# In three of four batches GpSimd applies the third norm and forms the rows' places

## The chip, the cores and the metric

The kernel runs on one core of a Trainium2 chip. The metric is the device time of one execution in microseconds. The core has five engines that run side by side and meet at semaphores: TensorE (PE in the profile, with PEld for its weight loads), VectorE (DVE), ScalarE (ACT), GpSimd (POOL) and SyncE (SP, which here only issues transfers). GpSimd also issues transfers, the indirect ones.

## The reference, cut to what matters

One decoder block over x of shape (4, 512, 128): a gated Toeplitz mixer, a cross attention with ReLU features (16 heads), and a mixture of 8 experts of which each row takes the best 2. Every part is applied to the layer norm of x, and its result is added to x. The change concerns the norm ahead of the experts and the routing.

```python
x = x + _L0_attn_ref(_layernorm(x), ...)            # mixer
x = x + _L0_xattn_ref(_layernorm(x), ctx_1024, ...) # attention, 16 heads
x = x + _L0_ffn_ref(_layernorm(x), ...)             # experts

def _layernorm(x, axis=-1, eps=1e-05):
    m = jnp.mean(x, axis=axis, keepdims=True)
    v = jnp.var(x, axis=axis, keepdims=True)
    return (x - m) / jnp.sqrt(v + eps)

# in _L0_ffn_ref
logits = xf @ router_w.T
routing = jax.nn.softmax(logits, axis=-1)
top_w, top_i = lax.top_k(routing, K)                # K = 2 of E = 8
top_w = top_w / jnp.sum(top_w, axis=-1, keepdims=True)
# ... every expert's silu(g) * u, w_down, weighted by top_w and summed
```

## The kernel before

The 2,048 rows are handled as 4 batches of 512 rows, each in 4 tiles of 128 rows by 128 columns (`X[:, TPB * m + t, :]`). Below, batches are counted 0 to 3. The program has three stages: the mixer (until about 88 us), attention (until about 209 us), and the experts.

Attention runs batch after batch, 16 heads each. For a head, TensorE forms the features (L246 to L248) and, three heads later, the numerators (L1151, `num`), ScalarE makes `q`, and VectorE's `weighted_sum` takes a reciprocal (L885) and four updates of `X` (L889). While batch n is in attention, batch m = n - 1 is routed beside it. For each engine the place of a routing step is written out by hand, by the head k behind which it stands in that engine's program; each engine runs its program strictly in order.

For batch m the routing runs so:

- VectorE, ahead of head 0: `third_moments` (L895, L898), mean and variance of the 4 tiles.
- GpSimd, `third_norm`: `var_eps` (L498), then a wait for `sent` (the scatters of batch m - 1 have landed, so that `rows` may be overwritten), then `rstd` by a power (L503), then the target numbers into `rows` (L504).
- VectorE, behind head 1 (`DVE_NORM`): its own `third_norm`, four instructions (L903) that write the normed tiles into `rows` and count `y3_done`.
- TensorE, behind the numerators of head 3 of the batch in attention (`PE_Y3` = 6): `turn_rows`, four transposes of `rows` (L1017), which wait for `y3_done`; ScalarE copies them to `y3T` and copies `rows` a second time; TensorE forms the logits one head later (L1163).
- VectorE, behind heads 3 to 7 (`DVE_ROUTE`): softmax, the two best, `chosen`, `taken`, the weights. TensorE, behind its step 10, waits for `taken` and counts ranks with matmuls (L1170 to L1178).
- VectorE, behind head 7: `slots` and `places` (L955 to L962): `slot_e` = rank plus base, `slot_k` = that times `chosen`, a sum over the experts into `slot_f`, `base` plus the batch's totals, and `slot_i` as integers.
- GpSimd, `scatter` (L518): 8 indirect transfers that write the batch's rows to `dispatched` at `slot_i`. They wait for `route`, which every VectorE step of the routing counts.

Batch 3 is routed beside the first expert blocks. In batch 2's turn VectorE also builds the table of expert blocks, from head 8 on (L837 and following), out of `base`. SP waits for the first part of that table and for the scatters of batches 0 to 2 (L362), and then loads block after block: 128 rows of `dispatched` (`xb`, L368) and an expert's weights (L372). TensorE transposes a block (L1218) and multiplies (L1226, L1236), and GpSimd sends the result (L538).

Of the kernel before, what the change touches and what calls it, by code (L numbers as in the profile page):

```python
# [16 lines left out]
ALU = mybir.AluOpType  # L17
ACT = mybir.ActivationFunctionType
AX = mybir.AxisListType

P = 128
# [35 lines left out]
def decoder_kernel(nc, x, ctxT, wuv, bu, bv, woaT, bo, coef, wk, wv, wq, wo, projT, router, wgu, wd,  # L57
                   out, xs, ys):
    with ExitStack() as ctx:
# [208 lines left out]
        PE_MIXER, PE_Y2, ACT_Y2, DVE_Y2, POOL_LN2 = 1, 6, 6, 3, 2  # L268
        POOL_NORM = 3
        SCATTER = (13, 13, 14, 15)  # L270
        DVE_NORM = 1
        DVE_ROUTE = (3, 4, 4, 4, 5, 5, 5, 6, 7, 7)
        ACT_Y3 = 6
        ACT_EXP = 8
        PE_Y3, PE_LOGITS, PE_RANKS = 6, 7, 10
        ROUTE_STEPS = 24
        TAKEN_STEP = 16
        FILLS = 3 * 16
        ROWS_EARLY, WORDS_EARLY, ROWS_LATE, WORDS_LATE = 21, 24, 50, 53
# [16 lines left out]
        def wait_alone(eng, semaphore, value):  # L296

            eng.wait_ge(semaphore, value)
            if not isinstance(value, int):
                eng.sem_inc(waits_passed, 1)  # L300
# [92 lines left out]
        def _(pool):  # L393
# [101 lines left out]
            def third_norm(m):  # L495

                wait_alone(pool, ln3_moments, m * TPB + TPB)
                g.tensor_scalar(var_eps[:, :], moments_b[:, :, 1], LN_EPS, None, ALU.add).then_inc(ln3_step, 1)  # L498

                if not isinstance(m, int) or m > 0:  # L500
                    wait_alone(pool, sent, m * 16 * TOPK * TPB)
                pool.wait_ge(ln3_step, m * 2 + 1)
                g.tensor_tensor(rstd[:, :], var_eps[:, :], p_mhalf[:, 0:TPB], ALU.pow).then_inc(ln3_step, 1)  # L503
                g.tensor_copy(rows[:, :, :, P].bitcast(I32),  # L504
                              batch4(dest, m).rearrange("p a k t -> p (a k) t")).then_inc(dest_done, 1)

            def batch4(t, m):
                return t[:, m:m + 1, :, :] if isinstance(m, int) else t[:, bass.ds(m, 1), :, :]

            def scatter(m, t):  # L510

                if t == 0:
                    pool.wait_ge(dest_done, m + 1)
                    pool.sem_inc(waits_passed, 1)
                    wait_alone(pool, y3_twice, m + 1)
                    wait_alone(pool, route, m * ROUTE_STEPS + ROUTE_STEPS + 1)
                for k in range(TOPK):
                    g.indirect_dma_start(  # L518
                        out=xs, out_offset=bass.IndirectOffsetOnAxis(ap=slot_i[:, t, k:k + 1], axis=0),
                        in_=rows[:, k, t, :], in_offset=None).then_inc(sent, 16)  # L520

            def attention(n, m):
                for k in range(H):
                    if m is None and k == POOL_LN2:
                        ln2(NB - 1)
                    if m is not None and k == POOL_NORM:
                        third_norm(m)
                    for t in range(TPB):
                        if m is not None and k == SCATTER[t]:
                            scatter(m, t)  # L530
# [147 lines left out]
        def _(dve):  # L678
# [130 lines left out]
            def over(ap, dim, shape):  # L809
                return ap.unsqueeze(dim).broadcast_to(shape)  # L810
# [95 lines left out]
            def routing(m):  # L906
# [10 lines left out]

                def softmax_start():
                    dve.wait_ge(logits_full, m + 1)
                    step(lambda: v.tensor_reduce(l_max[:, :], logits, AX.X, ALU.max), False)  # L920
                    step(lambda: v.tensor_tensor(l_sub[:, :, :], logits, over(l_max[:, :], 2, e3), ALU.subtract))

                def softmax_sum():
# [34 lines left out]
                def places():  # L958

                    step(lambda: v.tensor_reduce(slot_f[:, :, :], slot_k[:, :, :, :], AX.X, ALU.add))  # L960
                    step(lambda: v.tensor_tensor(base[:, :], base[:, :], total, ALU.add), False)
                    step(lambda: v.tensor_copy(slot_i[:, :, :], slot_f[:, :, :]))  # L962
                    assert count[0] == ROUTE_STEPS, count[0]
                return [softmax_start, softmax_sum, softmax_end, top, top_index, choose, take, weights, slots, places]

            def attention(n, m):
                if m is not None:
                    third_moments(m)
                    steps = list(zip(DVE_ROUTE, routing(m), strict=True))
                for k in range(H):  # L970
                    if m is None and k == 0:
                        residual(NB - 1)
                    weighted_sum(n, k)
                    if m is None and k == 0:
                        second_norm(NB - 1)
                    if m is None and k == DVE_Y2:
                        y2T_low(NB - 1)
                    if m is not None:
                        if k == DVE_NORM:
                            third_norm(m)  # L980
                        for at, step in steps:
                            if at == k:
                                step()
                        if n == NB - 1 and k >= H // 2:
                            i = 4 * (k - H // 2)
                            table_steps(0, EARLY, i, i + 4)
# [313 lines left out]
```

## Time and profile before

| | us |
|---|---|
| median of 3 runs | 303.09 |
| lowest, highest | 300.99, 303.63 |
| the profiled execution's own time | 302.12 |
| its span, first to last instruction | 300.3 |

| engine | busy us | share of the span |
|---|---|---|
| TensorE (PE) | 257.6 | 86% |
| VectorE (DVE) | 191.6 | 64% |
| ScalarE (ACT) | 169.0 | 56% |
| GpSimd (POOL) | 134.4 | 45% |

A row of a timeline names start, duration, engine, line, operation, result and operands, count, and in brackets the idle time ahead of it with what ended it. Rows of one kind that stand together are merged, so a row with x4 spans four instructions.

### The profile page before, as it was taken

What the parts mean: (1) busy time and instruction counts of PE and PEld (TensorE: products, weight loads), DVE (VectorE), ACT (ScalarE), POOL (GpSimd) and SP (SyncE); (2) the same over time, 40 slices, a digit from 0 to 9 for tenths busy, and PEclk for the clock granted to TensorE, in tenths of its full rate; (3) what the DMA queues carried; (4) which work ended last, traced back from release to release, by engine and by line L of the source; (5) the groups of instructions that cost most, each with busy time, mean ns of one, the idle gap of its engine ahead of it and who ended that gap; (6) DMA issues with size and microseconds to landing.
All of it is one profiled execution on the core that took longest, in us unless ns stands there. A gap on an engine that the chain in (4) does not pass through costs nothing.

```text
span 300.3 us, 5874 instructions
## 1 busy us (share of the span) xinstructions
PE 257.6 (86%) x1700; PEld 217.3 (72%) x1700; DVE 191.6 (64%) x731; ACT 169.0 (56%) x347; POOL 134.4 (45%) x193
## 2 busy tenths in 40 slices
PE   7979995999989999989998999865888989787800
PEld 4638683686779999968896998744878989687800
DVE  5755735658669888899879897999286222121206
ACT  2556462464688777757775777640374665454500
POOL 4659999991101001007400740171147777663610
PEclk9999998999999999999999999995599999999975
DMA  7999999910003000001000100012578888776448
GB/s 209 300 210 182 183 189 185 182 21 0 2 11 130 2 2 1 1 2 44 27 3 0 46 28 1 2 53 76 174 198 224 224 228 241 205 211 185 131 144 276
DMA packets 38448, 34.06 MB, mean 113 GB/s; under 512 B 3582, under 2 KB 31235, under 8 KB 38289
## 3 DMA queue, kind: packets, MB, share of 16 engines
q1 hardware_dynamic: 35312, 28.96, 42.9%
q0 software_dynamic: 2272, 4.24, 4.0%
q10 hardware_dynamic: 832, 0.49, 0.6%
q8 instruction: 15, 0.25, 0.4%
q14 instruction: 17, 0.13, 0.2%
HBM read 19.80 MB, written 14.32 MB: 114 GB/s over the span
## 4 chain that ended last, share of the span: by engine, by line
PE 49%; DVE 21%; POOL 13%; DMA 7%; issue 6%; SPq 2%; ACT 1%; ACTq 0%; DVEq 0%; POOLq 0%
PE num L1151 13%; PE bank L1226 7%; DVE X L889 7%; DMA xb<-dispatched 4%; PE num L1236 3%; PE bank L246 3%; PE bank L248 3%; PE bank L247 3%; PE bank L1114 2%; PE num L1092 2%; PE bank L1017 2%; POOL xn L480 2%; POOL X L468 2%; PE bank L1056 2%; DVE X L1008 2%
## 5 line engine op out<-in xcount | busy, mean ns | idle before, releaser
L1151 PEld LDWEIGHTS num<-kvw_sb,q 128*128 128x128 f32 x512 | 66.9, 194 | 14.8 <-ACT q L555 6.6
L889 DVE SCALAR_TENSOR_TENSOR X<-num,rden,X 128x128 f32<-128x128 f32 x256 | 72.1, 344 | 6.6
L1151 PE MATMUL num<-kvw_sb,q 128*128 128x130 f32 x512 | 70.4, 282 | 5.2 <-DVE X L889 5.2
L518 POOL DMA_INDIRECT dispatched<-rows,slot_i x32 | 31.3, 979 | 56.6 <-DVE slot_i L962 48.1
L638 ACT ACTIVATE relu_z<-bank 128x512 f32<-128x512 f32 x64 | 38.1, 596 | 24.6 <-PE bank L248 24.2
L538 POOL DMA_INDIRECT expert_out<-yo,xb x39 | 38.1, 976 | 26.4 <-ACT yo L668 15.6
L996 DVE TENSOR_TENSOR hid<-bank,silu_g 128x256 f32<-128x256 f32 x39 | 16.5, 423 | 43.6 <-ACT silu_g L664 43.6
L1226 PE MATMUL bank<-xT,wgu_sb 128*128 128x128 f32 x312 | 43.3, 284 | 1.1 <-issue 1.1
L555 ACT ACTIVATE q<-relu_z 128x512 f32<-128x512 f32 x64 | 40.4, 632 | 5.9 <-PE num L1151 0.4
L1226 PEld LDWEIGHTS bank<-xT,wgu_sb 128*128 128x128 f32 x312 | 39.6, 199 | 1.3 <-issue 1.3
L246 PE MATMUL bank<-y2T_hi,feat_hi 128*128 128x512 f32 x64 | 30.4, 475 | 0.1
L664 ACT ACTIVATE silu_g<-bank 128x256 f32<-128x256 f32 x39 | 14.9, 383 | 21.0 <-PE bank L1226 20.5
L1236 PE MATMUL num<-wd_sb,hid 128*128 x156 | 25.2, 285 | 1.5 <-ACT yo L668 0.6
L248 PE MATMUL bank<-y2T_hi,feat_lo 128*128 128x512 f32 x64 | 25.4, 397 | 0.0
L247 PE MATMUL bank<-y2T_lo,feat_hi 128*128 128x512 f32 x64 | 25.1, 393 | 0.0
L1236 PEld LDWEIGHTS num<-wd_sb,hid 128*128 128x128 f32 x156 | 21.0, 195 | 2.4 <-issue 2.3
L762 DVE TENSOR_SCALAR kp<-num 77x512 f32<-77x512 f32 x16 | 10.9, 682 | 17.0 <-PE num L248 17.0
L1218 PE MATMUL num<-ident,xb 128*128 128x128 f32 x39 | 11.9, 305 | 9.5 <-DMA xb<-dispatched 8.2
L555 ACT ACTIVATE vw<-num 77x512 f32<-77x512 f32 x16 | 9.5, 594 | 18.2 <-PE num L248 14.8
L555 ACT ACTIVATE xT<-num 128x128 f32<-128x128 f32 x39 | 10.6, 271 | 15.9 <-PE num L1218 15.8
L1092 PEld LDWEIGHTS num<-vw,kp 77*128 77x128 f32 x128 | 16.8, 190 | 3.2 <-issue 1.9
L668 ACT ACTIVATE yo<-num,xb 128x128 f32<-128x128 f32 x39 | 14.3, 367 | 6.3 <-PE num L1236 4.0
(182 smaller groups left out, 421.7 us busy)
## 6 DMA issues: line engine op xcount, KB each, us to landing
wgu_sb<-in_wgu SPq DMA_DIRECT2D x39, 256.0 KB, 3.1
dispatched<-pad_row SPq DMA_DIRECT2D x3, 2795.0 KB, 36.2
xb<-dispatched SPq DMA_DIRECT2D x39, 65.0 KB, 2.9
y_back<-expert_out SPq DMA_DIRECT2D x4, 512.0 KB, 4.9
wd_sb<-in_wd SPq DMA_DIRECT2D x1, 1024.0 KB, 4.8
out<-X SPq DMA_DIRECT2D x4, 256.0 KB, 2.4
X<-in_x SPq DMA_DIRECT2D x3, 256.0 KB, 6.7
expert_out<-yo,xb POOLq DMA_INDIRECT x39, 3.5
```

The costliest lines, as they stand in the source:

```text
L246: nc.tensor.matmul(ps, a_hi, b_hi, start=start, stop=False)
L247: nc.tensor.matmul(ps, a_hi, b_lo, start=False, stop=False)
L248: return nc.tensor.matmul(ps, a_lo, b_hi, start=False, stop=stop)
L518: g.indirect_dma_start(out=xs, out_offset=bass.IndirectOffsetOnAxis(ap=slot_i[:, t, k:k + 1], axis=0), in_=rows[:, k, t, :], in_offset=Non ...
L538: g.indirect_dma_start(out=ys, out_offset=bass.IndirectOffsetOnAxis(ap=xb[:, s % XRING, P:P + 1].bitcast(I32), axis=0), in_=yo[:, s % XRIN ...
L555: return a.activation(dst, src, ACT.Copy, **kw)
L638: a.activation(relu_z[:, k % 2, :], z_bank[k % 2], ACT.Relu).then_inc(relu_done, 1)
L889: v.scalar_tensor_tensor(tile_of(n, t), banks[:, t // 2, t % 2, 0:P], rden[:, h % 2, t:t + 1], tile_of(n, t), ALU.mult, ALU.add).then_inc( ...
L1092: last = nc.tensor.matmul(ks_bank[u % 2][:, HA * i:HA * (i + 1)], kp[:, (u // 2) % 2, M * h:M * (h + 1)], vw[:, (u // 2) % 2, h, :], start ...
L1151: nc.tensor.matmul(num[:, 2 * (h % 2) + t // 2, HA * (t % 2):HA * (t % 2 + 1)], q[:, h % 4, part], kvw_h, start=True, stop=True).then_inc( ...
L1226: last = nc.tensor.matmul(gu_bank[j % 2][:, part], wgu_sb[:, s % WRING, part], xT[:, j % 2, :], start=True, stop=True)
L1236: last = nc.tensor.matmul(dn_bank[j % 2][:, 0:P], hid[:, j % 2, part], one_expert(wd_sb[:, bass.ds(e, 1), part]), start=c == 0, stop=c == 1)
```

## The change

In batches 0 to 2, GpSimd's `third_norm` also writes the four normed tiles (`rows`), which VectorE did behind head 1. VectorE keeps `slot_e` and `base`; GpSimd's new `place` does the multiplication with `chosen`, the sum over 8 experts as three additions, and the cast to `slot_i`, each step behind the one before it by a wait on `route`. Batch 3 is handled as before. VectorE's first softmax step now waits on `route`, which holds the places of the batch before.

```diff
--- before.py
+++ after.py
@@ -268,12 +268,11 @@
         PE_MIXER, PE_Y2, ACT_Y2, DVE_Y2, POOL_LN2 = 1, 6, 6, 3, 2
         POOL_NORM = 3
         SCATTER = (13, 13, 14, 15)
-        DVE_NORM = 1
-        DVE_ROUTE = (3, 4, 4, 4, 5, 5, 5, 6, 7, 7)
+        DVE_ROUTE = (3, 4, 4, 4, 5, 5, 5, 6, 7)
         ACT_Y3 = 6
         ACT_EXP = 8
         PE_Y3, PE_LOGITS, PE_RANKS = 6, 7, 10
-        ROUTE_STEPS = 24
+        ROUTE_STEPS, LAST_STEPS = 26, 24
         TAKEN_STEP = 16
         FILLS = 3 * 16
         ROWS_EARLY, WORDS_EARLY, ROWS_LATE, WORDS_LATE = 21, 24, 50, 53
@@ -501,8 +500,26 @@
                     wait_alone(pool, sent, m * 16 * TOPK * TPB)
                 pool.wait_ge(ln3_step, m * 2 + 1)
                 g.tensor_tensor(rstd[:, :], var_eps[:, :], p_mhalf[:, 0:TPB], ALU.pow).then_inc(ln3_step, 1)
+                if m < NB - 1:
+                    pool.wait_ge(ln3_step, m * 2 + 2)
+                    for t in range(TPB):
+                        g.tensor_scalar(rows[:, 0, t, 0:P], X[:, TPB * m + t, :], moments_b[:, t, 0:1], rstd[:, t:t + 1],
+                                        ALU.subtract, ALU.mult).then_inc(y3_done, 1)
                 g.tensor_copy(rows[:, :, :, P].bitcast(I32),
                               batch4(dest, m).rearrange("p a k t -> p (a k) t")).then_inc(dest_done, 1)
+
+            def place(m):
+                ke = [P, TPB, TOPK, E]
+                steps = [
+                    lambda: g.tensor_tensor(slot_k[:, :, :, :], chosen[:, :, :, :], slot_e[:, :, :].unsqueeze(2).broadcast_to(ke), ALU.mult),
+                    lambda: g.tensor_tensor(slot_k[:, :, :, 0:4], slot_k[:, :, :, 0:4], slot_k[:, :, :, 4:8], ALU.add),
+                    lambda: g.tensor_tensor(slot_k[:, :, :, 0:2], slot_k[:, :, :, 0:2], slot_k[:, :, :, 2:4], ALU.add),
+                    lambda: g.tensor_tensor(slot_f[:, :, :], slot_k[:, :, :, 0], slot_k[:, :, :, 1], ALU.add),
+                    lambda: g.tensor_copy(slot_i[:, :, :], slot_f[:, :, :]),
+                ]
+                for i, step in enumerate(steps):
+                    pool.wait_ge(route, m * ROUTE_STEPS + 21 + i + 1)
+                    step().then_inc(route, 1)
 
             def batch4(t, m):
                 return t[:, m:m + 1, :, :] if isinstance(m, int) else t[:, bass.ds(m, 1), :, :]
@@ -513,7 +530,7 @@
                     pool.wait_ge(dest_done, m + 1)
                     pool.sem_inc(waits_passed, 1)
                     wait_alone(pool, y3_twice, m + 1)
-                    wait_alone(pool, route, m * ROUTE_STEPS + ROUTE_STEPS + 1)
+                    wait_alone(pool, route, m * ROUTE_STEPS + (ROUTE_STEPS if m < NB - 1 else LAST_STEPS) + 1)
                 for k in range(TOPK):
                     g.indirect_dma_start(
                         out=xs, out_offset=bass.IndirectOffsetOnAxis(ap=slot_i[:, t, k:k + 1], axis=0),
@@ -525,6 +542,7 @@
                         ln2(NB - 1)
                     if m is not None and k == POOL_NORM:
                         third_norm(m)
+                        place(m)
                     for t in range(TPB):
                         if m is not None and k == SCATTER[t]:
                             scatter(m, t)
@@ -917,7 +935,7 @@
 
                 def softmax_start():
                     dve.wait_ge(logits_full, m + 1)
-                    step(lambda: v.tensor_reduce(l_max[:, :], logits, AX.X, ALU.max), False)
+                    step(lambda: v.tensor_reduce(l_max[:, :], logits, AX.X, ALU.max))
                     step(lambda: v.tensor_tensor(l_sub[:, :, :], logits, over(l_max[:, :], 2, e3), ALU.subtract))
 
                 def softmax_sum():
@@ -960,7 +978,15 @@
                     step(lambda: v.tensor_reduce(slot_f[:, :, :], slot_k[:, :, :, :], AX.X, ALU.add))
                     step(lambda: v.tensor_tensor(base[:, :], base[:, :], total, ALU.add), False)
                     step(lambda: v.tensor_copy(slot_i[:, :, :], slot_f[:, :, :]))
-                    assert count[0] == ROUTE_STEPS, count[0]
+                    assert count[0] == LAST_STEPS, count[0]
+
+                def early_slots():
+                    dve.wait_ge(rank_full, m + 1)
+                    step(lambda: v.tensor_tensor(slot_e[:, :, :], rank, over(base[:, :], 1, e3), ALU.add), False)
+                    step(lambda: v.tensor_tensor(base[:, :], base[:, :], total, ALU.add))
+                    assert count[0] == ROUTE_STEPS - 5
+                if m < NB - 1:
+                    return [softmax_start, softmax_sum, softmax_end, top, top_index, choose, take, weights, early_slots]
                 return [softmax_start, softmax_sum, softmax_end, top, top_index, choose, take, weights, slots, places]
 
             def attention(n, m):
@@ -976,8 +1002,6 @@
                     if m is None and k == DVE_Y2:
                         y2T_low(NB - 1)
                     if m is not None:
-                        if k == DVE_NORM:
-                            third_norm(m)
                         for at, step in steps:
                             if at == k:
                                 step()
```

On GpSimd, the place is the routing of batch 0: `rstd` is the power, `dest` the table of target numbers. Before:

```order
L498 TENSOR_SCALAR var_eps<-moments_b 128x4
L503 TENSOR_TENSOR rstd<-var_eps,p_mhalf 128x4
L504 COPY rows<-dest 128x8
L518 DMA dispatched<-rows,slot_i 16512x130 x8
L498 TENSOR_SCALAR var_eps<-moments_b 128x4
```

Of the change, at the same place:

```order
L497 TENSOR_SCALAR var_eps<-moments_b 128x4
L502 TENSOR_TENSOR rstd<-var_eps,p_mhalf 128x4
L506 TENSOR_SCALAR rows<-X,moments_b,rstd 128x128 x4
L508 COPY rows<-dest 128x8
L514 TENSOR_TENSOR slot_k<-chosen,slot_e 128x64
L515 TENSOR_TENSOR slot_k<-slot_k 128x8x4
L516 TENSOR_TENSOR slot_k<-slot_k 128x8x2
L517 TENSOR_TENSOR slot_f<-slot_k 128x8
L518 CAST slot_i<-slot_f 128x8
L535 DMA dispatched<-rows,slot_i 16512x130 x8
L497 TENSOR_SCALAR var_eps<-moments_b 128x4
```

Four norm instructions and five small ones now stand between the power and the scatters, and so ahead of the next batch's `var_eps`.

On VectorE, the first place is the beginning of batch 1's turn in attention, where batch 0 is routed: the moments, heads 0 and 1, then head 2. Before:

```order
L898 BN_AGGR moments_b<-stats 128x2 x4
L885 RECIPROCAL rden<-num 128x4
L889 SCALAR_TENSOR_TENSOR X<-num,rden,X 128x128 x4
L885 RECIPROCAL rden<-num 128x4
L889 SCALAR_TENSOR_TENSOR X<-num,rden,X 128x128 x4
L903 TENSOR_SCALAR rows<-X,moments_b,rstd 128x128 x4
L885 RECIPROCAL rden<-num 128x4
```

Of the change:

```order
L916 BN_AGGR moments_b<-stats 128x2 x4
L903 RECIPROCAL rden<-num 128x4
L907 SCALAR_TENSOR_TENSOR X<-num,rden,X 128x128 x4
L903 RECIPROCAL rden<-num 128x4
L907 SCALAR_TENSOR_TENSOR X<-num,rden,X 128x128 x4
L903 RECIPROCAL rden<-num 128x4
```

The four writes of `rows` are gone, and head 2 follows head 1 at once.

The second place on VectorE is behind head 7 of the same turn. Before:

```order
L889 SCALAR_TENSOR_TENSOR X<-num,rden,X 128x128 x4
L955 TENSOR_TENSOR slot_e<-bank,base 128x32
L956 TENSOR_TENSOR slot_k<-chosen,slot_e 128x64
L960 TENSOR_REDUCE slot_f<-slot_k 128x8
L961 TENSOR_TENSOR base<-base,bank 128x8
L962 CAST slot_i<-slot_f 128x8
L885 RECIPROCAL rden<-num 128x4
```

Of the change:

```order
L907 SCALAR_TENSOR_TENSOR X<-num,rden,X 128x128 x4
L985 TENSOR_TENSOR slot_e<-bank,base 128x32
L986 TENSOR_TENSOR base<-base,bank 128x8
L903 RECIPROCAL rden<-num 128x4
L907 SCALAR_TENSOR_TENSOR X<-num,rden,X 128x128 x4
```

Three of five instructions are gone between heads 7 and 8.

## Rows read from the trace of the kernel before

**Rows 1.** The page's chain that ended last, its shares by engine.

```profile
PE 49%; DVE 21%; POOL 13%; DMA 7%; issue 6%; SPq 2%; ACT 1%; ACTq 0%; DVEq 0%; POOLq 0%
```

**Rows 2.** Timeline of VectorE, batch 1 in attention, batch 0 routed.

```profile
120.58 1.11 DVE L903 TENSOR_SCALAR rows<-X,moments_b,rstd 128x128 f32<-128x128 f32 x4
...
124.81 0.19 DVE L920 TENSOR_REDUCE l_max<-bank 128x4 f32<-128x32 f32 x1 [0.48 <-PE bank L1163]
...
133.58 0.18 DVE L955 TENSOR_TENSOR slot_e<-bank,base 128x32 f32<-128x32 f32 x1
133.80 0.22 DVE L956 TENSOR_TENSOR slot_k<-chosen,slot_e 128x64 f32<-128x64 f32 x1
...
134.19 0.15 DVE L961 TENSOR_TENSOR base<-base,bank 128x8 f32<-128x8 f32 x1
134.38 0.17 DVE L962 CAST slot_i<-slot_f 128x8 int32<-128x8 f32 x1
134.46 0.18 DVE L885 RECIPROCAL rden<-num 128x4 f32<-128x4 f32 x1
```

**Rows 3.** Timeline of TensorE: the transposes of batches 0 to 2, and two waits.

```profile
121.74 0.66 PE L1017 MATMUL bank<-ident,rows 128*128 128x128 f32 x4
...
135.50 1.14 PE L1151 MATMUL num<-kvw_sb,q 128*128 128x130 f32 x8 [0.37 <-DVE X L889]
...
151.07 0.66 PE L1017 MATMUL bank<-ident,rows 128*128 128x128 f32 x4
...
180.42 0.66 PE L1017 MATMUL bank<-ident,rows 128*128 128x128 f32 x4
...
211.00 0.48 PE L1218 MATMUL num<-ident,xb 128*128 128x128 f32 x1 [2.03 <-DMA xb<-dispatched]
```

**Rows 4.** Timeline of GpSimd in attention: powers, first and last scatters.

```profile
118.44 1.04 POOL L503 TENSOR_TENSOR rstd<-var_eps,p_mhalf 128x4 f32<-128x4 f32 x1
...
135.50 1.25 POOL L518 DMA_INDIRECT dispatched<-rows,slot_i  x1 [15.86 <-DVE slot_i L962]
...
144.61 0.96 POOL L518 DMA_INDIRECT dispatched<-rows,slot_i  x1 [0.30 <-issue]
...
147.84 1.05 POOL L503 TENSOR_TENSOR rstd<-var_eps,p_mhalf 128x4 f32<-128x4 f32 x1
...
173.70 0.95 POOL L518 DMA_INDIRECT dispatched<-rows,slot_i  x1 [0.30 <-issue]
...
177.20 1.05 POOL L503 TENSOR_TENSOR rstd<-var_eps,p_mhalf 128x4 f32<-128x4 f32 x1
...
203.12 0.96 POOL L518 DMA_INDIRECT dispatched<-rows,slot_i  x1 [0.30 <-issue]
```

**Rows 5.** Timeline of GpSimd in the mixer stage: small and larger elementwise work.

```profile
12.23 0.20 POOL L439 TENSOR_TENSOR ln<-ln 128x4 f32<-128x4 f32 x1
12.52 0.23 POOL L440 TENSOR_SCALAR ln<-ln 128x4 f32<-128x4 f32 x1
...
44.96 1.26 POOL L473 TENSOR_TENSOR X<-X,bias_o 128x512 f32<-128x512 f32 x1
```

**Rows 6.** Lines L480 and L468 by themselves: duration ns, minimum, median, maximum.

```profile
L480 POOL TENSOR_SCALAR xn<-X,moments,ln x12: 786/794/3376, 23.0 to 58.6; 128x128 f32<-128x128 f32 x12
...
L468 POOL TENSOR_SCALAR X<-X,ln x16: 441/444/2427, 26.1 to 67.3; 128x128 f32<-128x128 f32 x16
```

**Rows 7.** Windows: us, busy PE, PEld, DVE, ACT, POOL, PEclk, DMA share, GB/s.

```profile
146.20:146.40 0.20, 0.20 (x2) 0.16 (x2) 0.20 (x2) 0.20 (x1) 0.00 (x0) 1.00 0.56 187
146.40:146.60 0.20, 0.20 (x3) 0.16 (x2) 0.20 (x2) 0.20 (x1) 0.00 (x0) 1.00 0.02 0
...
203.50:204.00 0.50, 0.50 (x4) 0.50 (x3) 0.47 (x4) 0.00 (x0) 0.50 (x1) 0.50 0.11 33
...
219.50:220.00 0.50, 0.00 (x0) 0.00 (x0) 0.47 (x6) 0.50 (x1) 0.00 (x0) 1.00 1.17 168
```

**Rows 8.** SP's wait at L362 by itself: duration ns, first and last start.

```profile
L362 SPq EVENT_SEMAPHORE  x1: 17/17/17, 205.4 to 205.4; - x1
```

## What it will do to the time: a blind prediction

> **What bounds the kernel now.** I read the page's chain that ended last first: TensorE carries 49% of it and VectorE 21% [rows 1], so an edit on VectorE or GpSimd counts only where one of them releases TensorE. Next, the timelines of the three turns in which a batch is routed beside attention, engine beside engine. There the reader is to see three hand-overs.
>
> First, the normed rows. VectorE writes them between 120.58 and 121.69 [rows 2], and TensorE, which has only then come through its program to that point, transposes them at 121.74 [rows 3]. The norm is just in time. Second, the logits: VectorE's softmax starts at 124.81 after 0.48 us of waiting for TensorE [rows 2]. VectorE has no work left over from before at that point. Third, the places: VectorE does them from 133.58 to 134.55 and goes on to head 8 at 134.46 (instructions overlap a little) [rows 2]; TensorE waits 0.37 us for VectorE's update at 135.50 [rows 3]. In between, softmax, choice and ranks form one chain over both engines, so a late start of the logits moves all of it.
>
> GpSimd's timeline comes third: a power of 1.04 us at 118.44, then nothing until the scatters, of which the last of the batch starts at 144.61; the next power stands at 147.84 [rows 4]. Last, the way to the experts: SP passes its wait for scatters and table at 205.4 [rows 8], the last scatter having started at 203.12 [rows 4], and TensorE at 211.00 has waited 2.03 us for a block [rows 3]. So lateness of the last scatters is lateness of the expert stage.
>
> **What the change removes from VectorE.** The four norm instructions leave 1.02 us (120.58 to 121.60, where head 2 starts; the last one's end overlaps). This gains nothing: VectorE would wait that much longer for the logits. Behind head 7, `base` moves up to where `slot_k` stood, 133.80, and head 8 follows 0.08 us later, as it followed `slot_i` (134.38 to 134.46): 133.88 instead of 134.46, 0.58 us less [rows 2]. Of this TensorE sees at most the 0.37 us that it waits there [rows 3].
>
> **What it adds on GpSimd, the norm.** The four instructions have the form of L480: subtract, multiply, two values per partition, 128x128. Their row says 786 ns at least and 794 in the median [rows 6]. The nearest other row is L468, multiply and add in the same shape, 444 ns; the longest one, held up in the mixer stage, took 3376 ns [rows 6]. I take 794, the same operation. A dependent step on GpSimd starts 0.09 us after the one before (12.23 plus 0.20 to 12.52) [rows 5]. For batch 0: the power ends at 119.48, plus 0.09, plus 4 x 0.794, is 122.75; TensorE starts 0.05 us later, as it does behind VectorE now, at 122.80 instead of 121.74. **The transposes are 1.1 us late**, and everything behind them in TensorE's program with them.
>
> The Trainium skill says, in "GPSIMD Engine Reference", section "Engine selection", that elementwise work is about 2 times slower on GpSimd than on VectorE for two inputs, and about as fast as the line for one. By that rule the norm, with one tensor read, would be in time, which is the first rival below; L480's row disagrees with it.
>
> **The places.** Five small instructions replace three on VectorE. A 128x4 one takes 0.20 us and a 128x512 one 1.26 [rows 5], so about 0.002 us an element: 0.33, 0.26, 0.22 and 0.21 for 64, 32, 16 and 8 elements and 0.21 for the cast, 1.23 in all, with five steps of 0.09, 1.68. They start when `base` ends, 133.95 (0.15 long [rows 2]), and end at 135.63 instead of 134.55: **the scatters start 1.1 us later** than the rest of the routing. Bounds: five at 0.20 give 0.85; five at the power's 1.04 give 5.05. The nearest rows are the small ones, so I take 1.1.
>
> **The wait that closes the loop.** Before the power, GpSimd waits until the scatters of the batch before have landed; behind that wait stand the norm, the places and the next scatters, and TensorE's transposes wait for the norm. The last scatter starts at 144.61 and its packets are through by about 146.45 [rows 4, 7]; with 0.15 us for the semaphore, an estimate, it lands 2.0 us after its start. The bound above is 2.28, since SP went on at 205.4 with a start at 203.12 [rows 4, 8]. Now this wait has some slack; with scatters late it loses it.
>
> **The sum**, as lateness against before:
> - Batch 0: transposes 1.1 late; TensorE no longer waits 0.37 behind head 7, so the turn ends 0.7 late.
> - Batch 1: by its moments the power could start at 147.84 + 0.7 = 148.5. By the scatters, 144.61 + 1.1 + 1.1 + 2.0 + 0.1 (to pass the wait) = 148.9. It takes the later. Power, step and norm are 1.05 + 0.09 + 3.18, plus 0.05: 153.3 instead of 151.07 [rows 3, 4]. 2.2 late, and 1.8 at the turn's end.
> - Batch 2: moments 177.20 + 1.8 = 179.0, scatters 173.70 + 2.2 + 1.1 + 2.1 = 179.1 [rows 4]; transposes at 183.5 instead of 180.42 [rows 3], 3.1 late. From here to the end of attention VectorE leads, because the table of blocks lies between its heads, so the full 0.58 comes off: attention ends 2.5 late.
> - Expert stage: the last scatter lands at 203.12 + 3.1 + 1.1 + 2.0 = 209.3, the table is ready by 205.4 + 2.5 = 207.9; SP goes on at 209.3 instead of 205.4, **3.9 us late**. I carry this unchanged to the end: batch 3's norm stays on VectorE and its moments are only 2.5 late, so nothing else moves the stage further.
>
> The profiled execution took 302.12 us with a span of 300.3; 3.9 more is 306.0. That execution lies 0.97 under the median of its kernel, 303.09, from which it would be 307.0. I take 306.5, between the two.
>
> What covers the rest: GpSimd has been idle for 15.86 us when the scatters start [rows 4], so the norm displaces nothing of its own; the extra wait of the softmax's first step on `route` is for places that were done some ten us before.
>
> **The rivals.**
> 1. *The norm is in time* (not slower). It takes at most (121.69 - 119.57) / 4 = 0.53 us an instruction; L468's 0.444 would do. Then only the savings count: TensorE leaves batches 0 and 1 0.37 us earlier each, the scatters lose 1.1 and gain 0.7, and SP goes on at 203.12 - 0.7 + 1.1 + 2.0 = 205.5 against 205.4: 302.2 by the profiled execution. For it: L468 has the same shape and bytes. Against: none of L480's 12 instructions was under 786 ns. 0.13. The page on GpSimd cited above speaks for this one.
> 2. *The experts take back what the scatters lose*: the stage may be ruled by attention's end rather than by the first block. Then 2.5 us remain, 304.6. Against: the 2.03 us wait for a block [rows 3]. 0.12.
> 3. *TensorE's clock falls in the new stalls*, of 1.1, 1.5 and 1.3 us. It runs at its upper level, 2.4 GHz, while idle for all of 219.50 to 220.00, but at 1.2 GHz in 203.50 to 204.00, after several heads in a row in which it waited for VectorE [rows 7]. A turn is 29.35 us (151.07 to 180.42 [rows 3]) for 16 heads, 1.8 a head; a head or two at half the clock cost 1.8 to 3.6 us per fall: 308 to 310 for one, more for three. Against: each new stall stands alone. 0.10.
> 4. *GpSimd is dearer*: one norm instruction a batch held up as in the mixer stage (3.38 instead of 0.79) makes each turn some 2.6 us later, near 314; places at 1.04 us a step near 318. Against the first: the powers of [rows 4] took 1.04 and 1.05 us while VectorE was updating `X`, so those updates do not hold GpSimd up. 0.07.
>
> **How the numbers follow.** The forecast has 0.58; its own range, with places from 0.85 to 2 and a landing up to 2.28, is 305 to 309. Rivals 1 and 2 lie at 302 to 305, 3 and 4 above 308. To leave out no more than 2 in 10, the range reaches from 302.5 to 309.5. About 1% is what a measurement of this kernel can tell from no change; that is 306.1 from 303.09, and 305.1 from the profiled execution. Slower by over 1%: about two thirds of the forecast's 0.58, and rivals 3 and 4, 0.56. Within 1%: the rest of the forecast and nearly all of rivals 1 and 2, 0.40. Faster by over 1%, for which I find no mechanism that pays 3 us: 0.04.
>
> **What would show it.** In the changed profile: GpSimd's norm at 0.79 us an instruction, ending near 122.75; the transposes near 122.8, 153.3 and 183.5, with waits for GpSimd's `rows` ahead of them; the powers of batches 1 and 2 starting right after a scatter has landed; the five places in 1.7 us; SP's wait passing near 209.3. The forecast is wrong if the norm instructions take half of that, if the powers still start right behind the moments, or if the first block comes late and the end does not.

## The result, and the profile after

| | before, us | after, us |
|---|---|---|
| median (10 runs of each) | 302.78 | 308.61 |
| lowest, highest | 299.58, 303.63 | 306.73, 309.78 |
| the profiled execution's own time | 302.12 | 307.38 |
| its span | 300.3 | 305.7 |

The changed kernel takes 1.0209 times as long as before (95% interval 1.0173 to 1.0245), 5.8 us more in the medians. The forecast was 306.5: right in sign and in where the loss arises, 2.1 us short in size.

The page of the changed kernel, busy time and the chain that ended last by engine:

```profile
PE 259.1 (85%) x1700; PEld 219.3 (72%) x1700; DVE 186.8 (61%) x710; ACT 169.5 (55%) x347; POOL 146.2 (48%) x220
...
PE 30%; POOL 21%; DVE 18%; issue 9%; SPq 9%; DMA 9%; ACT 1%; ACTq 0%; POOLq 0%; DVEq 0%
```

VectorE is 4.8 us less busy and GpSimd 11.8 us more, as the change says. What costs time is in the chain: GpSimd's share rose from 13% [rows 1] to 21%. An engine that was spare on average has moved onto the path. The timeline of GpSimd in the routed turns shows where; it answers to [rows 4]:

```profile
117.92 1.04 POOL L502 TENSOR_TENSOR rstd<-var_eps,p_mhalf 128x4 f32<-128x4 f32 x1
119.06 3.13 POOL L506 TENSOR_SCALAR rows<-X,moments_b,rstd 128x128 f32<-128x128 f32 x4
...
134.91 0.32 POOL L514 TENSOR_TENSOR slot_k<-chosen,slot_e 128x64 f32<-128x64 f32 x1 [12.57 <-DVE base L986]
...
136.21 0.19 POOL L518 CAST slot_i<-slot_f 128x8 int32<-128x8 f32 x1
137.34 1.24 POOL L535 DMA_INDIRECT dispatched<-rows,slot_i  x1 [0.94 <-POOL slot_i L518]
...
146.46 0.96 POOL L535 DMA_INDIRECT dispatched<-rows,slot_i  x1 [0.30 <-issue]
147.74 0.23 POOL L497 TENSOR_SCALAR var_eps<-moments_b 128x4 f32<-128x4 f32 x1 [0.32 <-DVE moments_b L916]
148.88 1.05 POOL L502 TENSOR_TENSOR rstd<-var_eps,p_mhalf 128x4 f32<-128x4 f32 x1 [0.90 <-DMA dispatched<-rows,slot_i]
150.03 3.13 POOL L506 TENSOR_SCALAR rows<-X,moments_b,rstd 128x128 f32<-128x128 f32 x4
...
178.42 0.95 POOL L535 DMA_INDIRECT dispatched<-rows,slot_i  x1 [0.30 <-issue]
...
180.79 1.05 POOL L502 TENSOR_TENSOR rstd<-var_eps,p_mhalf 128x4 f32<-128x4 f32 x1 [0.55 <-DMA dispatched<-rows,slot_i]
```

The norm takes 3.13 us, the five places 1.49 (134.91 to 136.40), and the powers of batches 1 and 2 now wait for a transfer, 0.90 and 0.55 us, where before they followed the moments. They start 2.42 and 2.37 us after the last scatter of the batch ahead started. By lines, the norm's twelve instructions (duration ns, minimum, median, maximum):

```profile
L506 POOL TENSOR_SCALAR rows<-X,moments_b,rstd x12: 788/794/808, 119.1 to 184.3; 128x128 f32<-128x128 f32 x12
```

TensorE's timeline, the rows that answer to [rows 3], with the first expert block of the changed kernel at the end:

```profile
122.25 0.66 PE L1041 MATMUL bank<-ident,rows 128*128 128x128 f32 x4 [1.08 <-POOL rows L506]
...
135.83 1.08 PE L1175 MATMUL num<-kvw_sb,q 128*128 128x130 f32 x8
...
153.21 0.66 PE L1041 MATMUL bank<-ident,rows 128*128 128x128 f32 x4 [1.92 <-POOL rows L506]
...
185.13 0.66 PE L1041 MATMUL bank<-ident,rows 128*128 128x128 f32 x4 [1.57 <-POOL rows L506]
...
213.93 0.48 PE L1242 MATMUL num<-ident,xb 128*128 128x128 f32 x1 [3.04 <-DMA xb<-dispatched]
```

None of the three transposes had waited before. Now they wait 4.6 us together, and the numerators behind head 7 no longer wait at 135.83 (0.37 before). The block at 213.93 is the first one of the changed kernel. The row of [rows 3] at 211.00 is the second block of the kernel before; its first came at 208.49, after a shorter wait:

```profile
208.49 0.48 PE L1218 MATMUL num<-ident,xb 128*128 128x128 f32 x1 [1.46 <-DMA xb<-dispatched]
```

One thing more stands in the windows of the changed kernel (columns as in [rows 7]):

```profile
152.00:152.50 0.50, 0.00 (x0) 0.00 (x0) 0.50 (x3) 0.00 (x0) 0.50 (x2) 1.00 0.00 0
...
154.00:154.50 0.50, 0.50 (x3) 0.41 (x2) 0.00 (x0) 0.50 (x2) 0.00 (x0) 0.50 0.00 0
...
157.00:157.50 0.50, 0.50 (x4) 0.50 (x5) 0.00 (x0) 0.00 (x0) 0.00 (x0) 0.65 0.00 0
```

After the longest stall, from 151.3 to 153.2, TensorE's clock is at its lower level, 1.2 GHz, from 153.9 to about 157.3. In these 3 us lie a head's numerators and the logits for which VectorE waits.

In two of the experiments below, `r6` and `r10`, the profiled execution was a slow one, so their last two stretches are left out of the table.

### The profile page after: what moved, and what is told of

It reads as the page before. It is cut to its first block, busy times and chain, and to the rows that moved or that the text cites. A ratio compares the mean times of both kernels' runs of the same rounds, so it can differ in the third digit from the quotient of the medians.

```text
span 305.7 us, 5884 instructions
## 1 busy us (share of the span) xinstructions
PE 259.1 (85%) x1700; PEld 219.3 (72%) x1700; DVE 186.8 (61%) x710; ACT 169.5 (55%) x347; POOL 146.2 (48%) x220
## 4 chain that ended last, share of the span: by engine, by line
PE 30%; POOL 21%; DVE 18%; issue 9%; SPq 9%; DMA 9%; ACT 1%; ACTq 0%; POOLq 0%; DVEq 0%
PE num L1175 7%; DVE X L907 6%; POOL dispatched L535 5%; SPq L371 3%; SPq L364 3%; POOL rows L506 3%; DMA xb<-dispatched 3%; DMA dispatched<-rows,slot_i 3%; SPq L367 3%; PE bank L1138 2%; PE num L1116 2%; PE bank L1250 2%; POOL xn L479 2%; PE bank L1041 2%; PE bank L246 2%
## 5 line engine op out<-in xcount | busy, mean ns | idle before, releaser
L573 ACT ACTIVATE xT<-num 128x128 f32<-128x128 f32 x39 | 10.6, 272 | 16.5 <-PE num L1242 16.5
L514 POOL TENSOR_TENSOR slot_k<-chosen,slot_e 128x64 f32<-128x64 f32 x3 | 1.0, 320 | 38.7 <-DVE base L986 38.7
```

The source lines that it names most:

```text
L573: return a.activation(dst, src, ACT.Copy, **kw)
```

## The experiments

Each kernel's profile is split at four marks: the start of batch 0's `var_eps` (118.13 us before, 117.61 in the changed kernel; what the kernels do ahead of it is the same in all), batch 2's transposes, batch 2's last scatter, and the first expert block on TensorE. Stalls are TensorE's idle time ahead of the three transposes.

| kernel | stalls, us | `var_eps` 0 to transposes 2 | to last scatter | to first block | to the end | time, ratio (95%) |
|---|---|---|---|---|---|---|
| before | none | 62.29 | 22.70 | 5.37 | 91.8 | 1 |
| the change | 1.08, 1.92, 1.57 | 67.52 | 23.61 | 5.19 | 91.8 | 1.0209 (1.0173 to 1.0245) |
| again, `r1` | 1.10, 1.89, 1.66 | 68.01 | 23.61 | 5.24 | 91.3 | 1.0184 (1.0127 to 1.0242) |
| a third time, `r11` | 1.08, 1.90, 1.58 | 65.83 | 23.59 | 5.22 | 92.8 | 1.0214 (1.0154 to 1.0274) |
| norm only, `r2` | 1.09, 1.19, 1.17 | 65.71 | 22.73 | 5.31 | 91.6 | 1.0149 (1.0098 to 1.0201) |
| places only, `r3` | none | 61.07 | 23.59 | 5.68 | 91.6 | 1.0001 (0.9967 to 1.0035) |
| half the norm, `r6` | none | 61.57 | 22.65 | | | 0.9995 (0.9962 to 1.0028) |
| two buffers, `r4` | 1.08, 1.11, 1.10 | 64.53 | 23.59 | 5.22 | 92.8 | 1.0101 (1.0064 to 1.0138) |
| wait behind the power, `r7` | 1.08, 1.18, 1.18 | 64.72 | 23.59 | 5.29 | 91.7 | 1.0109 (1.0057 to 1.0161) |
| busy stall, `r5` | 0.17, 1.57, 0.79 | 66.56 | 23.60 | 6.19 | 92.6 | 1.0183 (1.0121 to 1.0245) |
| busier stall, `r10` | 0.17, 0, 0.24 | 65.92 | 23.61 | | | 1.0216 (1.0168 to 1.0265) |
| places of two batches, `r8` | none | 61.07 | 22.76 | 5.27 | 92.5 | 0.9969 (0.9938 to 0.9999) |
| half norm, two places, `r9` | none | 60.36 | 22.70 | 5.21 | 92.3 | 0.9977 (0.9950 to 1.0004) |
| ranks later, `r12` | 0, 0.4, 0.2 | 61.74 | 22.78 | 5.21 | 91.8 | 1.0016 (0.9984 to 1.0049) |

The last profile column varies by 1.5 us with no order in it: within that, what attention loses, the experts neither return nor enlarge. In every profile, that of before included, TensorE's clock is at its lower level for 7 to 14 us around the change from attention to experts (203.0 to 217.0 before), so that such a fall is nothing new there.

**The change taken apart.** First the change itself on another chip, then each half alone: the norm on GpSimd with VectorE keeping the places, and the places on GpSimd with VectorE keeping the norm.

> The change itself once more, for its profile and beside the parts below on one chip. Lateness theory (norm on GpSimd late for TensorE, scatters late through the places, both fed back through the wait for the landed scatters): transposes waited for 1.1, about 1.9 and 1.6 us in the three turns, SP's wait passes 4.8 us later than before by own times, 307.6 us, and 1.6 us more for each turn in which TensorE's clock falls behind the wait: 307.6 to 309.2. Rival (the clock fall of the profiled execution was chance and the rest of the loss lies elsewhere): a profile without a fall that is still 308.5 or more.

Norm only:

```diff
+                if m < NB - 1:
+                    pool.wait_ge(ln3_step, m * 2 + 2)
+                    for t in range(TPB):
+                        g.tensor_scalar(rows[:, 0, t, 0:P], X[:, TPB * m + t, :], ...)
...
-                        if k == DVE_NORM:
-                            third_norm(m)
```

> The norm of batches 0 to 2 on GpSimd as in the change, the places on VectorE as before. Lateness theory: each turn's transposes wait 1.1 us for GpSimd, nothing is saved behind head 7, the scatters never hold the power: 1.1, 2.2, 3.4 late, first block 3.4 late, so 306.2 us, 1.6 more for a clock fall. Rival (the places and the later scatters are the loss, the norm only a little): within 1 us of the kernel before.

Places only, against the change:

```diff
-                if m < NB - 1:
-                    pool.wait_ge(ln3_step, m * 2 + 2)
-                    for t in range(TPB):
-                        g.tensor_scalar(rows[:, 0, t, 0:P], X[:, TPB * m + t, :], ...)
...
+                        if k == DVE_NORM:
+                            third_norm(m)
```

> The places of batches 0 to 2 on GpSimd as in the change, the norm on VectorE as before. Lateness theory: TensorE gains 0.37 us behind head 7 in batches 0 and 1, scatters start 1.1 us later against it, the power of the next batch still ends ahead of VectorE's norm, SP's wait passes 0.4 us later than before: 303.2 us, no difference to be measured. Rival (the places are the loss): 304.5 or more.

The change took 308.51 us again, the norm alone 305.95 and the places alone 301.88, beside 302.38 of before. The norm alone loses 3.4 us in attention. Its powers have no transfer to wait for, as two rows of its GpSimd show (the last scatter of batch 0, then the power of batch 1 right behind the moments):

```profile
146.03 0.96 POOL L522 DMA_INDIRECT dispatched<-rows,slot_i  x1 [0.30 <-issue]
...
149.22 1.05 POOL L502 TENSOR_TENSOR rstd<-var_eps,p_mhalf 128x4 f32<-128x4 f32 x1
```

So its three stalls are nearly equal. The places alone give attention 1.2 us and take 0.9 at the scatters: no difference. The later scatters hold up the next powers here too (0.90 and 0.73 us), but VectorE's norm behind them is still in time, and no transpose waits. They cost attention something only beside GpSimd's norm.

**Half the norm.** As the norm-only kernel, but GpSimd writes tiles 2 and 3 and VectorE tiles 0 and 1.

```diff
+                    for t in range(2, TPB):
+                        g.tensor_scalar(rows[:, 0, t, 0:P], X[:, TPB * m + t, :], ...)
...
-                for t in range(TPB):
+                for t in range(TPB if m == NB - 1 else 2):
```

> Of batches 0 to 2, GpSimd norms tiles 2 and 3, VectorE tiles 0 and 1 behind head 1; places on VectorE as before. Lateness theory: GpSimd's two end 119.57 + 1.59 = 121.16, VectorE's two near 121.1, both ahead of TensorE's arrival at 121.7: no new wait, within 0.5 us of the kernel before. Rival (GpSimd beside VectorE slows both, or the hand-over from GpSimd costs, whatever the norm's end): a wait for GpSimd's rows ahead of the transposes and 1 to 3 us more.

No stall and no loss, 302.42. It is the 1.5 us more of GpSimd work between power and transposes (3.13 instead of 1.59) that turns the same move from free to 1.5% slower.

**The wait for the scatters.** Two ways to take it off the norm's path. With two buffers for `rows` the norm of a batch need not wait until the batch ahead has been sent:

```diff
-        rows = sb("rows", [P, TOPK, TPB, ROW])
+        rows2 = sb("rows", [P, 2, TOPK, TPB, ROW])
...
+                    if m and i == len(steps) - 1:
+                        wait_alone(pool, sent, m * 16 * TOPK * TPB)
```

> The change, with two buffers for the scattered rows in turn, so that in batches 1 and 2 power and norm no longer wait for the landed scatters (the cast to slot_i does, long after). Lateness theory: powers start right behind the moments, transposes wait 1.1 to 1.2 us in all three turns instead of 1.1, 1.9, 1.6; after waits that short the clock did not fall in earlier profiles, so no fall; first block 3.7 late instead of 4.8: 306.5 us. Rival (the wait for the scatters is not what lengthens the second stall): as the change, 308.5.

Or the wait is only moved behind the power:

```diff
-                if not isinstance(m, int) or m > 0:
+                if m == NB - 1:
                     wait_alone(pool, sent, m * 16 * TOPK * TPB)
                 pool.wait_ge(ln3_step, m * 2 + 1)
                 g.tensor_tensor(rstd[:, :], var_eps[:, :], p_mhalf[:, 0:TPB], ALU.pow).then_inc(ln3_step, 1)
+                if 0 < m < NB - 1:
+                    wait_alone(pool, sent, m * 16 * TOPK * TPB)
```

> The change, with GpSimd's wait for the landed scatters moved from ahead of the power to behind it in batches 1 and 2. Lateness theory: the power (1.05 us) runs while the scatters land, so the norm is bound by the moments again: stalls of 1.1 to 1.3 us, no clock fall, 306.5 us, like two buffers. Rival: no change from 308.5, if not the wait but GpSimd's being busy with the scatters themselves holds the norm.

305.73 and 305.77: about half of the loss is gone either way, a ratio of 1.010 instead of 1.020. In the second kernel the norm of batch 1 starts 2.82 us after the last scatter of batch 0 (148.46), 0.18 us behind the power, so the wait is hidden by the power:

```profile
150.06 1.05 POOL L502 TENSOR_TENSOR rstd<-var_eps,p_mhalf 128x4 f32<-128x4 f32 x1
151.28 0.81 POOL L508 TENSOR_SCALAR rows<-X,moments_b,rstd 128x128 f32<-128x128 f32 x1 [0.18 <-POOL rstd L502]
```

The stalls are back at 1.1 to 1.2 us, which is the norm itself, and neither profile has TensorE's clock fall behind one of them. Up to the transposes of batch 2 they are 1.1 and 1.3 us shorter than the profile of the change without such a fall (`r11`) and about 3 us shorter than the first, so part of the gain may be the clock's.

**The clock.** Extra matmuls of 512 columns, whose result is overwritten, keep TensorE at work ahead of the transposes: 4 each time in the first kernel, and 4, 8 and 6 in the second.

```diff
+                if m < NB - 1:
+                    for i in range((4, 8, 6)[m]):
+                        nc.tensor.matmul(t_bank, feat_hi[:, 0:P], batch(y2T_hi, m), start=True, stop=True)
                 pe.wait_ge(y3_done, m * TPB + TPB)
```

> The change, with four extra 512-column matmuls ahead of the transposes of batches 0 to 2 (their result is overwritten unread), about 0.95 us of work inside a wait of 1.1 to 1.9 us. Clock theory (TensorE's clock fell in turn 1 because it stood idle for 1.9 us, and that fall costs 1.6 us): idle time ahead of the transposes near 0.2, 1.0 and 0.7 us, transposes at the same moments, no fall in the turns, 1.6 us below the change: about 307. Rival (the fall costs nothing that is not hidden, or comes anyway): 308.5.

> The changed kernel, with extra matmuls of 512 columns ahead of the transposes of batches 0, 1 and 2 (4, 8 and 6 of them, into the bank that the transposes overwrite), so that TensorE computes where it had stood idle for 1.08, 1.92 and 1.57 us. It does more work, none of which is used. If the clock that falls behind the long stall of batch 1 is what the prediction left out: idle ahead of the transposes 0.3 us or less each, granted clock 1.00 through batch 0's logits in that turn, 30.4 us or less from the transposes of batch 1 to those of batch 2 (31.92 in the change), and about 1.6 us less than the change in the run beside it: about 307, ratio 1.014. Rival: the fall costs nothing that GpSimd's late rows and places don't cost anyway: same time as the change beside it, and a turn of 31 to 32 us.

> The changed kernel as it is, beside the one with the busier stall on the same chip. Theory: waits of about 1.1, 1.9 and 1.6 us ahead of the three transposes, the granted clock at half for some 3 us or more behind the one of 1.9 us and not behind the other two, 31.9 to 32.4 us from the transposes of batch 1 to those of batch 2, ratio 1.019 to 1.021. Rival: the fall in two profiles of the change was chance and not a part of it: no fall here, a turn of 30.5 us, and a ratio near 1.014.

No gain is seen in the time: 308.79 and 308.19, the second beside 307.82 for the change. With six runs each, the intervals of these ratios reach 0.5 to 0.6% to either side, as much as the 1.6 us that was expected, so the times alone don't exclude it. The third profile of the change says why one has to be careful with the others. Its stall of batch 1 was 1.90 us and the clock stayed at its upper level, 2.4 GHz, in attention (windows of `r11`):

```profile
153.00:153.50 0.50, 0.00 (x0) 0.00 (x0) 0.50 (x2) 0.00 (x0) 0.50 (x1) 1.00 0.00 0
154.50:155.00 0.50, 0.50 (x5) 0.50 (x6) 0.00 (x0) 0.00 (x0) 0.01 (x1) 1.00 0.00 0
155.00:155.50 0.50, 0.50 (x4) 0.42 (x3) 0.00 (x0) 0.39 (x1) 0.00 (x0) 1.00 0.00 0
```

In `r1` it was at the lower level for twice as long as in the first profile, about 7 us from 155.9 on. Two of its windows:

```profile
159.00:159.50 0.50, 0.50 (x2) 0.40 (x3) 0.43 (x3) 0.00 (x0) 0.00 (x0) 0.50 0.00 0
162.50:163.00 0.50, 0.50 (x3) 0.39 (x2) 0.47 (x6) 0.00 (x0) 0.00 (x0) 0.71 0.00 0
```

So two profiles of the change had the fall behind such a stall (1.92 and 1.89 us), and one had none (1.90). The turn from batch 1's transposes to batch 2's took 31.92 and 32.40 us with a fall, 30.27 without; 30.40 and 30.31 in the two kernels with extra matmuls. **A fall costs 1.65 to 2.1 us of that turn.** The two kernels with extra matmuls had no fall in attention and a turn as short as one without. That the extra matmuls prevent the fall is not shown: one profile of the change in three had none either.

Where the gain went is partly seen. In the first of these kernels the scatters of batch 0 landed later, so that batch 1's transposes were 3.2 us late instead of 2.7. Its power of batch 1 came 2.96 us after the last scatter of batch 0 had started:

```profile
147.19 0.96 POOL L535 DMA_INDIRECT dispatched<-rows,slot_i  x1 [0.30 <-issue]
...
150.15 1.05 POOL L502 TENSOR_TENSOR rstd<-var_eps,p_mhalf 128x4 f32<-128x4 f32 x1 [1.47 <-DMA dispatched<-rows,slot_i]
```

And its first block came 6.19 us after the last scatter, where the others in the table took 5.2 to 5.7; in `r10`, whose delay lies ahead of batch 0's `var_eps` (at 121.89), it was 6.10. SP passed its wait for the scatters 3.3 us after the last one had started in both of these kernels (from 208.49 and 211.42), and 2.3 us after it in the change (from 208.74):

```profile
L361 SPq EVENT_SEMAPHORE  x1: 17/17/17, 211.0 to 211.0; - x1
...
L361 SPq EVENT_SEMAPHORE  x1: 17/17/17, 211.8 to 211.8; - x1
...
L361 SPq EVENT_SEMAPHORE  x1: 17/17/17, 214.7 to 214.7; - x1
```

The lines are those of the change, of `r5` and of `r10`. So `r5` loses 0.55 us and then 1.0 of the 1.65, and by the table its first block is 6.0 us late against before, as in the first profile of the change. The other twelve profiles have this last wait at 2.3 to 2.4 us. No run explains why the extra matmuls, 20 us and more earlier, should delay it.

**What the two free halves give together.** Places of batches 0 and 1 alone (batch 2's stay on VectorE, as their delay goes straight to the experts), then these with half the norm and the wait behind the power (the edits shown above, together; VectorE's two tiles of batches 1 and 2 now wait for the landed scatters too), then the same with two buffers and TensorE's ranks and VectorE's slots one head later in two turns.

```diff
-                        place(m)
+                        if m < NB - 2:
+                            place(m)
```

> Only the places, and only those of batches 0 and 1, on GpSimd; norm and batch 2 on VectorE as before. In the profile with the places alone the transposes of successive turns were 28.71 and 28.75 us apart instead of 29.33 and 29.35. Theory: the same 0.6 us a turn for two turns, and the last scatters not late, so 1.2 us below before: 301.2 us, 0.4%. Rival (the gain is used up at the table of blocks or in the expert stage): no difference.

> The two halves that cost nothing by themselves, together: of the norm of batches 0 to 2 GpSimd writes tiles 2 and 3 and VectorE tiles 0 and 1, and the places of batches 0 and 1 are GpSimd's, those of batch 2 VectorE's. If the gains add, the stretch from batch 0's `var_eps` to the transposes of batch 2, 62.29 us before, is shorter by 0.72 (as with half the norm, 61.57) and by 1.22 (as with the places of two batches, 61.07), so about 60.4, and the time is 1.9 us under that of before: about 300.4, ratio 0.994. Rival: both gains are the same wait taken away once (TensorE waiting for VectorE), so that together they give no more than the larger: 61.1 and ratio 0.997.

```diff
-                        if k == PE_RANKS:
+                        if k == (PE_RANKS + 1 if m < NB - 2 else PE_RANKS):
```

> The kernel of the run beside it (norm shared between GpSimd and VectorE, places of batches 0 and 1 on GpSimd), with `rows` in two buffers, and with TensorE's ranks of batches 0 and 1 one step later (behind its step 11) and VectorE's slots of these batches behind head 8. In before TensorE waits about 0.5 us a turn for `taken` ahead of the ranks (1.6 us over the three). If that wait is on the path, two turns are 0.5 us shorter each: stretch from batch 0's `var_eps` to the transposes of batch 2 about 59.4, time about 3 us under before, ratio 0.990. Rival: the wait moves to the next thing that TensorE needs of VectorE (the update of `X`), or the scatters one step later take it back through the wait ahead of the next power: then no shorter than the run beside it.

In attention the gains add as expected: 1.22 us for the first and 1.93 for the second (62.29 to 60.36). GpSimd's rows of the second show both halves in time:

```profile
145.77 0.96 POOL L538 DMA_INDIRECT dispatched<-rows,slot_i  x1 [0.30 <-issue]
147.01 0.24 POOL L498 TENSOR_SCALAR var_eps<-moments_b 128x4 f32<-128x4 f32 x1 [0.28 <-DVE moments_b L920]
147.33 1.05 POOL L503 TENSOR_TENSOR rstd<-var_eps,p_mhalf 128x4 f32<-128x4 f32 x1
148.55 1.59 POOL L509 TENSOR_SCALAR rows<-X,moments_b,rstd 128x128 f32<-128x128 f32 x2 [0.18 <-POOL rstd L503]
```

The times are 301.53 beside 302.18, and 301.00 beside 302.20: by the ratios 0.3% and 0.2% less. The first interval ends just under 1 and the second includes it, so neither gain is more than a hint in the time, and the second is less than the 0.6% expected. The later ranks made attention 1.4 us longer than that (61.74 instead of 60.36); the time is 301.87, no gain. The wait for `taken` shrank from 1.6 to 0.5 us, the waits for VectorE's updates of `X` grew from 5.1 to 6.7, and TensorE waits 0.6 us for GpSimd's rows, because the later scatters keep GpSimd busy until its next `var_eps`. Both parts of the rival came true.

## Why the prediction was right, and where it fell short

Lateness at the transposes of batches 0, 1 and 2, counted from batch 0's `var_eps`:

| | predicted | the change | `r1` | `r11` |
|---|---|---|---|---|
| batch 0 | 1.1 | 1.0 | 1.1 | 1.0 |
| batch 1 | 2.2 | 2.7 | 2.7 | 2.6 |
| batch 2 | 3.1 | 5.2 | 5.7 | 3.5 |
| its last scatter | 4.2 | 6.1 | 6.6 | 4.4 |

- **The norm, 4 x 0.794 us: right.** L506 has a median of 794 ns, and the first stall is 1.08 us. VectorE wrote a tile every 0.26 us (1.02 us for four [rows 2]). The Trainium skill's rule in "GPSIMD Engine Reference", "Engine selection", that one-input work on GpSimd runs at about the line's rate, does not hold for this form at 128 elements a partition; the row decides. Rival 1, the norm in time, is out; only half of it is in time (`r6`).
- **VectorE's 1.02 us gain nothing: right.** VectorE waits for the logits instead: 1.5 us over the three turns before, 10.6 in the change.
- **Places, 1.1 us later: mis-sized by little.** Five steps took 1.49 us, not 1.68, and batch 2's scatters come 0.9 later.
- **"Of this TensorE sees at most the 0.37 us that it waits there": too small.** With the places alone a turn takes 28.71 us (121.24 to 149.95) instead of 29.33: the whole 0.6 us that VectorE saves.
- **"It lands 2.0 us after its start": too short.** The powers started 2.36 to 2.42 us after the last scatter's start in all three profiles of the change, where the sum had 2.0 plus 0.1 to pass the wait. The 0.15 us for the semaphore stands in no row; the forecast's bound of 2.28, with the same 0.1, is about what was measured. That is 0.3 of the 0.4 to 0.5 us by which batch 1 is later than forecast; the rest is that the last scatter of batch 0 started 2.4 us late, not 2.2.
- **The loop through the wait for the scatters: right.** Powers of batches 1 and 2 wait for a transfer in the change, not with the norm alone; without the wait, attention is 1.1 to 1.3 us shorter than the change without a fall of the clock.
- **"Each new stall stands alone": the step that failed.** With it rival 3, a fall of the clock, was held to 0.10 and left out of the sum. It was there in two of three profiles, behind the one stall of 1.9 us, and cost 1.65 to 2.1 us, at and just under the lower end of the 1.8 to 3.6 that the rival named. In the table it is the step from batch 1 to batch 2: 2.6 and 3.1 us more, against 0.9 without a fall and 0.9 forecast.
- **Carried unchanged to the end: right.** Rival 2, the experts taking some back, finds no support: the first block to the end is 91.3 to 92.8 us in the profiles of the change, 91.8 before.

The lateness at batch 2's last scatter is 4.4 us without a fall, near the 4.2 forecast, and 6.1 and 6.6 with one. So in attention the fall is most of what the forecast lacked. For the whole time this is not shown: `r11`'s execution had no fall in attention and still took 308.01 us, as it reached batch 0's `var_eps` 0.7 us later than before and lost 1.0 among the experts. Over 24 runs of the change, the six with a mean granted clock of 0.955 or more average 307.0 us and the other 18 average 308.4; before has a mean clock of 0.958, and its times show no such order. This fits a cost of the clock, but a mean over the run doesn't say where it fell, and the kernels with extra matmuls, with 0.952 and 0.955 on average against 0.948 in those 24 runs, are not faster. That the measured 308.61 lies inside the forecast's own 305 to 309 is partly luck: that width was meant for dearer places and a slower landing, the places were cheaper than taken, and in the two profiles with a fall it is rival 3's term that fills it.

## What to carry to other kernels

Moving work to an idle engine is priced by the time between its input and its first reader, not by that engine's busy share: two tiles of the norm fitted beside VectorE's two and four did not, though GpSimd was idle for over 12 us right after. When the work moved also delays a transfer whose landing gates the next round of the same engine, the delay comes round again in each round; look for that wait, and move it as late as its buffer allows. And a sum that adds stalls on TensorE should carry the clock as a term, at the price that the trace shows for a stretch at the lower level.

## What the runs showed of the hardware that was not expected

**A single stall can be followed by a fall of the clock, and need not be.** After 1.89 and 1.92 us idle it fell, after 1.90 in `r11` it did not; none of the stalls from 1.08 to 1.66 us in the profiles of the change was followed by a fall. Between 100 and 200 us these two falls are the only ones in the fourteen profiles; that the stall causes them is inferred from this, and what decides between the three cases no run shows. In `r11` the clock fell in the expert stage, after 2.08 us without a block (windows; the fourth and fifth lines are at the lower level):

```profile
249.00:250.00 1.00, 0.04 (x1) 0.00 (x0) 0.42 (x1) 0.37 (x1) 0.69 (x2) 1.00 0.58 186
250.00:251.00 1.00, 0.00 (x0) 0.00 (x0) 0.00 (x0) 0.00 (x0) 0.89 (x1) 1.00 0.48 112
251.00:251.50 0.50, 0.38 (x3) 0.39 (x4) 0.00 (x0) 0.02 (x1) 0.30 (x1) 1.00 0.90 311
252.00:252.50 0.50, 0.50 (x4) 0.50 (x3) 0.00 (x0) 0.00 (x0) 0.20 (x2) 0.50 0.61 168
254.00:255.00 1.00, 1.00 (x6) 1.00 (x6) 0.00 (x0) 0.14 (x1) 0.72 (x1) 0.50 0.88 179
```

**One update of VectorE is late in batch 0's turn.** With all four tiles of the norm on GpSimd, TensorE waits 0.66 us for `X` at 129.91 where it waited 0.31 before; 0.44 with the norm alone, and 0.31 again with half of it or none. It is a third of a microsecond in one turn of three, and no run explains it.
